# Attention score products taken in turns between opposite row halves, with interleaved operand rows and a lag of 29 heads

### What is the reference?

```python
def attention(q_in, ctx):                      # once per layer
    q, k, v = heads(q_in @ Wq + bq), heads(ctx @ Wk + bk), heads(ctx @ Wv + bv)
    scores = einsum('bhqd,bhkd->bhqk', q, k) / sqrt(16)
    return einsum('bhqk,bhkd->bhqd', softmax(scores), v)

x = x + attention0(layernorm(x), ctx) @ Wo + bo
x = x + moe0(layernorm(x))                     # 8 experts, top 2, 256 inner features
x = x + attention1(layernorm(x), ctx)
x = x + moe1(layernorm(x))                     # 8 experts, up to 6 of them, 672 inner features
```

### Which lines change?

Three parts. The 16 rows of each stacked part no longer lie one after another: part r takes every third row, from row r of the half. The loads of a batch take both halves of one part before the next part. TensorE's order within a head is now transposed product of head h-29, plain product of head h, once per tile of 128, so that the two products always lie in opposite row halves; before, four products ran in one half and then four in the other, and the lag was 24 heads. Normalising comes two slots later behind the transposed products. The amount of work is the same.

```diff
-LEAD = 12
+LEAD = 14
+NORMALISE = NP + 5
+LEAD_HEADS = 2 * LEAD + 1
@@ Operands.stack
-                row = 64 * j + HD * r
-                sp.dma_start(bufs[b % NBUF][row:row + HD, :, :].bitcast(F32), src).then_inc(done, 16)
+                row = 64 * j + r
+                sp.dma_start(bufs[b % NBUF][row:row + 3 * HD - 2:3, :, :].bitcast(F32), src).then_inc(done, 16)
@@ Operands.load
-            for j in range(2):
-                for part in range(2):
+            for part in range(2):
+                for j in range(2):
@@ attend, tensor: scores(h, qt) and scores_T(h, kt) now issue one matmul each; the waits
@@ stand ahead of the first of a head, the semaphore is raised by the last
-                    if what == "sT":
-                        scores_T(k // 2, k % 2)
-                    elif what == "sc":
-                        scores(k // 2, k % 2)
+                    if what == "heads":
+                        for part in range(TB):
+                            if 0 <= k - LEAD_HEADS < 2 * SLOTS:
+                                scores_T(k - LEAD_HEADS, part)
+                            if k < 2 * SLOTS:
+                                scores(k, part)
@@ pe_order
-    for n in range(slots + LEAD + 6):
+    for n in range(slots + LEAD + 8):
         t = n - LEAD
         for j in range(2):
-            if 0 <= t < slots:
-                order.append(("sT", 2 * t + j))
-            if n < slots:
-                order.append(("sc", 2 * n + j))
+            k = 2 * n + j
+            if k < 2 * slots or 0 <= k - LEAD_HEADS < 2 * slots:
+                order.append(("heads", k))
@@
-            k = t - NP - 3 - qt
+            k = t - NORMALISE - qt
```

More of the change, by code:

```diff
@@ L567, in _, with scores @@
             def _(pe):
-                def scores(n, j):
+                def scores(h, qt):
+                    n, j = divmod(h, 2)
                     b, p = divmod(n, NP)
-                    if p == 0 and j == 0:
-                        operands.wait(pe, b)
                     rows = slice(64 * j, 64 * j + KR)
[L573 to L579, removed]
+                    if qt == 0:
+                        if p == 0 and j == 0:
+                            operands.wait(pe, b)
+                        if h >= BANKS:
+                            pe.wait_ge(sc_max, h - BANKS + 1)
+                    last = pe.matmul(sc[h % BANKS][:, qt, :], qs[b % NBUF][rows, p, qt * P:(qt + 1) * P],
+                                     ks[b % NBUF][rows, p, :], start=True, stop=True)
+                    if qt == TB - 1:
+                        last.then_inc(sc_mm, 1)
                 def maxima_T(b):
@@ L585, in maxima_T, with scores_T @@
                     last.then_inc(mT_mm, 1)
-                def scores_T(t, j):
+                def scores_T(h, kt):
+                    t, j = divmod(h, 2)
                     b, p = divmod(t, NP)
[L589 to L593, removed]
-                    rows = slice(64 * j, 64 * j + KR + 1)
[L595 to L599, removed]
+                    rows = slice(64 * j, 64 * j + KR + 1)
+                    if kt == 0:
+                        if p == 0 and j == 0:
+                            pe.wait_ge(m_in[b % NBUF], 32 * (b // NBUF + 1))
+                        if h >= BANKS:
+                            pe.wait_ge(exped, h - BANKS + 1)
+                    last = pe.matmul(sT[h % BANKS][:, kt * S:(kt + 1) * S],
+                                     ks[b % NBUF][rows, p, kt * P:(kt + 1) * P],
+                                     qs[b % NBUF][rows, p, :], start=True, stop=True)
+                    if kt == TB - 1:
+                        last.then_inc(sT_mm, 1)
                 def values(g):
@@ L639, in _ @@
             def _(dve):
-                for n in range(SLOTS + LEAD + 6):
+                for n in range(SLOTS + LEAD + 8):
                     if n < SLOTS:
@@ L655, in _ @@
                     for qt in range(TB):
-                        if t >= NP + 3 + qt and (t - NP - 3 - qt) % NP == 0 and (t - NP - 3 - qt) // NP < B:
-                            k = TB * ((t - NP - 3 - qt) // NP) + qt
+                        if t >= NORMALISE + qt and (t - NORMALISE - qt) % NP == 0 and (t - NORMALISE - qt) // NP < B:
+                            k = TB * ((t - NORMALISE - qt) // NP) + qt
                             o = pf[:].rearrange("p (h w) -> p h w", w=VW)
```

### What does the profiler show before the change?

The page is one execution under the profiler, slowest core; times in us unless marked ns, Lnnn a source line. Parts: engine busy times, 40 slices in busy tenths (PEclk is TensorE's granted clock), DMA queues, the critical chain, the costliest instruction groups (busy, mean ns, idle before and its releaser), DMA issues. The chain is left out here.

```text
span 1113.8 us, 21058 instructions
## 1 busy us (share of the span) xinstructions
PE 885.0 (79%) x7061; PEld 771.5 (69%) x7061; DVE 693.8 (62%) x1650; ACT 509.1 (46%) x1177; POOL 330.5 (30%) x372
## 2 busy tenths in 40 slices
PE   6869998674888844577999967239999999999995
PEld 5856565663778744566666556139999999999994
DVE  6877683565565534777588365936666566656553
ACT  4526567241443412342467634215555555545442
POOL 3230000101233227610011110753444444544443
PEclk9968799955999995786599765559999999999997
DMA  9878740840343325967684044003244244242223
GB/s 247 243 133 110 96 59 3 282 144 19 124 131 119 110 69 126 156 210 124 83 115 60 2 161 153 0 20 107 41 119 120 43 114 120 43 117 46 43 38 42
DMA packets 79401, 113.95 MB, mean 102 GB/s; under 512 B 10076, under 2 KB 67548, under 8 KB 77020
## 3 DMA queue, kind: packets, MB, share of 16 engines
q1 hardware_dynamic: 64668, 87.81, 33.2%
q0 software_dynamic: 14656, 25.18, 11.8%
HBM read 66.56 MB, written 39.71 MB: 95 GB/s over the span
## 5 line engine op out<-in xcount | busy, mean ns | idle before, releaser
L205 PE MATMUL m1experts_pg<-m1experts_xh,m_gh 128*128 128x256 f32 x616 | 174.4, 283 | 7.8 <-DVE m1experts_xl L1727 4.2
L207 PE MATMUL m1experts_pg<-m1experts_xl,m_gh 128*128 128x256 f32 x616 | 172.8, 280 | 0.0
L206 PE MATMUL m1experts_pg<-m1experts_xh,m_gl 128*128 128x256 f32 x616 | 172.6, 280 | 0.0
L1542 POOL DMA_INDIRECT out<-m1experts_ys,m1experts_sidx x56 | 90.4, 1615 | 120.8 <-DMA out<-m1experts_ys,m1experts_sidx 91.9
L205 PEld LDWEIGHTS m1experts_pg<-m1experts_xh,m_gh 128*128 128x128 f32 x616 | 116.4, 189 | 11.0 <-DVE m1experts_xl L1727 6.0
L207 PEld LDWEIGHTS m1experts_pg<-m1experts_xl,m_gh 128*128 128x128 f32 x616 | 116.5, 189 | 0.0
L206 PEld LDWEIGHTS m1experts_pg<-m1experts_xh,m_gl 128*128 128x128 f32 x616 | 116.5, 189 | 0.0
L647 DVE TENSOR_REDUCE a1attend_mx<-a1attend_sc 128x2 f32<-128x512 f32 x128 | 79.5, 685 | 23.4 <-PE a1attend_sc L577 23.3
L647 DVE TENSOR_REDUCE a0attend_mx<-a0attend_sc 128x2 f32<-128x512 f32 x128 | 79.5, 685 | 22.8 <-PE a0attend_sc L577 22.8
L1681 ACT ACTIVATE m1experts_sg<-m1experts_pg 128x256 f32<-128x256 f32 x140 | 53.2, 380 | 85.1 <-PE m1experts_pg L207 76.4
L1740 DVE TENSOR_TENSOR m1experts_hl<-m1experts_hf,m1experts_hh 128x256 fp32r<-128x256 f32 x140 | 59.4, 424 | 50.9 <-ACT m1experts_hh L1688 50.9
(11 more groups left out here) (364 smaller groups left out, 2441.7 us busy)
## 6 DMA issues: line engine op xcount, KB each, us to landing
m_graw<-in_gu SPq DMA_DIRECT2D x8, 1344.0 KB, 6.3
placed<-all_zeros SPq DMA_DIRECT2D x2, 3968.0 KB, 20.2
placed<-m0experts_ys SPq DMA_DIRECT2D x20, 256.0 KB, 2.4
m_draw<-in_dn SPq DMA_DIRECT2D x8, 640.0 KB, 7.7
m_graw<-in_gu SPq DMA_DIRECT2D x8, 512.0 KB, 3.7
a0heads_qs<-qh SPq DMA_DIRECT2D x24, 128.0 KB, 4.4
a0heads_ks<-kh SPq DMA_DIRECT2D x24, 128.0 KB, 7.5
a1heads_qs<-qh SPq DMA_DIRECT2D x24, 128.0 KB, 4.2
```

Of the source, the lines that this page charges most:

```text
L205: pe.matmul(out, lh, rh, start=start and a == 0, stop=False)
L206: pe.matmul(out, ll, rh, start=False, stop=False)
L207: last = pe.matmul(out, lh, rl, start=False, stop=stop and a == n - 1)
L1542: pool.indirect_dma_start(out=acc[t % len(acc)], out_offset=bass.IndirectOffsetOnAxis(ap=sidx[:, t:t + 1], axis=0), in_=ys[:, t, :], in_of ...
```

### How long did it take before?

| | before |
|---|---|
| median of 3 runs | 1111.05 us |
| the profiled execution's own time | 1115.6 us |
| its span in the profile | 1113.8 us |
| mean granted clock of TensorE | 0.848 |
| TensorE busy | 885.0 us (79%) |
| VectorE busy | 693.8 us (62%) |
| ScalarE busy | 509.1 us (46%) |
| first plain score product of the first and second attention | at 64.0 and 507.7 us |
| last plain score product of each | at 174.0 and 618.3 us |

### What was expected?

It took TensorE to set the pace at half clock and slightly at full clock, with VectorE's floor close behind. Gains of 5 + 7 + 5 less 5, about 12 us, gave 1099.5 us, range 1088 to 1111.

### Faster or slower?

The edit saved 2.9% of the run time.

The kernel after took 1080.37 us (median of 4 runs, 1078.69 to 1095.81) against 1112.1 us before: ratio 0.9713, 95% interval 0.9651 to 0.9775. The ratios here leave disturbed executions out on both sides, so they can differ a little from the ratio of the medians. The profiled execution took 1081.72 us, its span is 1079.9 us and its mean granted clock 0.860.

The account below looks back on a forecast made before the run.

Parts of the forecast that it names:

- Spread rows should shorten operand loads, which helps the same wait only.: Operand loads of both attentions: shorter, helping only the wait for the maxima's DMA, within the 5 us counted for waits.
- VectorE's floor is about 101 us.: Plain phase of either attention: 128 reductions of 0.685 us, 87.7 us, with normalising about 101, against 110 us.
- Alternating products pair up.: TensorE's score products: eight in 0.85 us; per four heads 0.7 us off at half clock, 0.35 at full clock.
- The longer lag also gives the maxima's DMA time: Waits for the maxima in both attentions: the 2 us one near 122 us and lesser ones go, 5 us.
- Waits cost clock.: First attention near 122 us: clock fell to 0.50 after a 2 us wait, which should go; 5 us with lesser waits.
- Filling and draining.: Ends of each attention: five more heads run on one engine alone, 2 to 3 us lost per attention.
- The counter-case: Drains and following stages: TensorE, with fewer cycles in use, gets half clock for longer, 1118 us; chance of slower 0.09.

### Why was the prediction wrong?

The forecast was faster by 12 us, 1099.5 us with a range of 1088 to 1111. The direction was right, the size was not: 32 us came, to 1080.37 us.

**The main cause.** Two limits lay close together, and the change lifts both. The first is the pace of the engines: one batch of 16 heads took 13.5 us at full clock, and with products alternating between row halves, a lag of 29 heads and the later normalising it takes 12.3 us. The second is the queue: the maxima's DMA stands behind twelve loads of 128 KB, and the next batch's transposed products wait for it. With contiguous rows the twelve took 13.7 to 16.0 us from the first issue to the last landing. That just about fitted behind batches of 13.5 us, with waits of 1 to 2 us, and does not fit behind batches of 12.3 us. With interleaved rows and the new load order they took 10.8 to 12.1 us, and no wait of over 0.5 us is left. Measured as whole kernels: alternation and longer lag with contiguous rows 1108.1 us (ratio 1.000), interleaved rows with the old order of products 1103.3 us (0.995), both together 1080.4 us (0.971). With contiguous rows, but the loads of the later batches left out, a batch too took 12.3 us, which shows that rows matter through the loads only.

The loads themselves, from the issue groups (KB each, median us from issue to landing), first with contiguous rows and the new order, then the kernel after:

```profile
a0heads_qs<-qh SPq DMA_DIRECT2D x24, 128.0 KB, 4.4
a0heads_ks<-kh SPq DMA_DIRECT2D x24, 128.0 KB, 7.6
```

```profile
a0heads_qs<-qh SPq DMA_DIRECT2D x24, 128.0 KB, 3.6
a0heads_ks<-kh SPq DMA_DIRECT2D x24, 128.0 KB, 4.2
```

While loads ran, most slices showed about 118 GB/s with contiguous rows and 160 to 200 GB/s with interleaved ones. Twelve times 128 KB at 118 GB/s is 13.3 us. The change altered rows and load order together, and no run parts them for these loads. But the projection writes the first two batches of each attention by the same kind of transfer in an order that did not change; there, again first contiguous and then interleaved:

```profile
a1heads_qs<-a1project_qh SPq DMA_DIRECT2D x8, 128.0 KB, 9.2
```

```profile
a1heads_qs<-a1project_qh SPq DMA_DIRECT2D x8, 128.0 KB, 5.2
```

So the rows quicken transfers by themselves; whether the load order adds to that stays open. By the Trainium skill, "SBUF — State Buffer", section "Door 1: the DMA port swizzle", a transfer's rate depends on how many of 16 ports its rows reach; by its table 16 neighbouring rows reach 4 ports (104 GB/s at 1 MiB on that page) and 16 rows spread over 48 reach 8 (189 GB/s for eight). The trace of this case agrees roughly, with transfers of 128 KB: 118 GB/s is somewhat above the 104, and 160 to 200 lies around the 189.

**"Spread rows should shorten operand loads, which helps the same wait only."** This step failed most. I took the waits for the maxima at the size they had before, 5 us for all of them, and gave the rows only a share in that. Alone, beside the old order of products, interleaved rows were indeed worth no more (1103.3 us, ratio 0.995). But the wait grows when the products get faster: with the new order and contiguous rows, the waits came to 12.1 us in both attentions, with a stretch at half clock beside each long one. Beside the new order the same rows took the time from 1108.1 to 1080.4 us, 28 us. A DMA share of 0.92 in the window of the wait was on the page and went unused.

**"VectorE's floor is about 101 us."** It was mis-sized. I multiplied 128 by the 685 ns of one reduction, but the group's own busy time was 79.5 us, 0.62 us each, since reductions overlap by a part of their length. With 79.5 in place of 87.7 us the same sum gives 92.8 us. The plain phase took 93.2 and 92.8 us, below the floor that I had and about at this one. This capped my gain at full clock: I allowed 5 us per attention, and the phase shortened by 16.8 and 17.7 us.

**Alternating products pair up.** Right in part: transposed and plain products in opposite halves start within 0.01 us of each other. With the lag changed by one head so that both lie in one half, and all else kept, the kernel took 1102.3 us, and one batch 13.3 instead of 12.3 us. But I had the gain in the wrong place. Products paired before as well, 62% of them, whenever two heads were ready, and after it is 80%, not all. At full clock three of a batch's four groups of four heads took 8.9 us together before, against 8.6 us after, where I had taken 0.35 us off each. The fourth, in which the maxima are transposed, went from 4.65 to 3.7 us. How much of that is due to the later normalising, which has no run of its own, stays open. The Trainium skill, "TensorEngine Tiling (Array Packing)", section "Key Properties", says that different tiles can execute weight loads and products in parallel; the trace agrees.

**"The longer lag also gives the maxima's DMA time."** Mostly wrong. The kernel before with nothing but a lag of 28 heads took 1106.9 us, ratio 1.003: the waits shrank but stayed. A longer lag does not make the loads ahead of the maxima any faster. On top of fast loads and alternating products, going from 25 to 29 heads took 0.4 us off each batch, and the medians went from 1092.2 to 1080.4 us, part of which is a half-clock stretch in the shorter lag's profile.

**Waits cost clock.** I saw that the clock fell to 0.50 after a wait of 2 us and named it, but priced only the wait. With contiguous rows and the new order, each of the four waits of 2.2 to 3.4 us went with a stretch at half clock; in the second attention the batch with the wait lost 3.3 us and the one behind it, at half clock, 3.0 us. Before, one batch of the first attention took 19.0 instead of 13.5 us, at half clock behind a wait of 2 us. After, no such wait is left.

**Filling and draining.** I charged 5 us net for both attentions. Filling, first plain to first transposed product, grew by only 1.9 us for five more heads (15.6 to 17.5 us), and these heads no longer pass at 0.84 us each in the paired stretch; the first attention's drain grew from 18.6 to 21.9 us. Net that is 3.3 + 1.9 - 4.2, 1 us per attention: the charge was some 3 us too high. The second attention's drain even fell from 23.6 to 21.9 us, since before it ran partly at half clock.

**The counter-case**, longer half clock in drains and later stages (1118 us), did not come: the rest of the span is 850.1 against 851.1 us.

How it adds up in the profiles: the plain phases shortened by 34.5 us together, the drains grew by 1.6. Outside the filling, before, 104 heads per attention took 94.4 and 94.9 us; at 13.5 us per 16 heads they would have taken 87.8, so waits and half clock cost 6.6 and 7.1 us. In the second attention this is nearly all one batch of 21.0 us at half clock, which no wait for the maxima explains. After, 99 heads took 75.7 and 75.2 us, all of it at the pace of 12.3 us per 16. So about 14 us are waits and half clock, 15 us are the faster pace (99 heads times 0.074 us, twice), and the rest is mostly the five heads that moved into the filling. What stays open is why the second attention reached full clock at about 518 us after, 6 us behind its first transposed product, and only at 556 us before, 33 us behind it. The two kernels with the old order and contiguous rows took 12 to 33 us for that, the old order with interleaved rows 13 and 18 us, the kernels with a single product per turn 6 to 16 us; no run here changes it by itself.

### What carries over to other kernels?

When a small DMA gates the next batch and stands in one queue behind large ones, compare the time of all that stands before it with the time of one batch, and not only the wait that the profile shows: whatever is just hidden becomes the limit as soon as the products get faster. Test parts of a change apart and together. Here either half alone was worth 0 to 0.5%, and both 2.9%. For an engine's floor take the busy time of the group over its count, not the mean duration of one instruction.

### What did the runs show of the hardware?

- The destination rows of a DMA bear on its rate: transfers of 128 KB in an unchanged order landed 9.2 us (median) after their issue onto neighbouring rows and 5.2 us onto every third row. The twelve loads of a batch, whose order changed too, ran near 118 GB/s and at 160 to 200 GB/s.
- Two products of 48 and 49 rows in opposite row halves start within 0.01 us, be they of one head or of two; in one half they start 0.12 us apart at full clock.
- VectorE's reductions of 128x512 from PSUM took 684 ns each, and six in a row 3.67 us, 0.60 us from start to start.
- With waits of TensorE of 1.8 to 3.4 us at full clock in mid-attention the clock fell each time, for 6.8 to 13.7 us; with waits of 1.0 and 1.1 us in the same place it did not.
